# Sixteen experts sorted over 1024 tokens instead of 512, with 24 blocks a pass and a step table

**Profiler page.** How to read it: one execution, slowest core, us unless ns; L and a number is a source line. 1 busy time by engine, 2 the same in 40 slices (tenths; PEclk the granted TensorE clock), 3 DMA queues, 4 the chain that set the end, 5 groups by cost and what they waited for, 6 DMA issues and landing times. The chain is left out here.

```text
span 4188.9 us, 86409 instructions
## 1 busy us (share of the span) xinstructions
PE 3204.4 (76%) x21516; PEld 2716.7 (65%) x21517; DVE 3177.1 (76%) x9424; ACT 2099.2 (50%) x6246; POOL 840.5 (20%) x1094
## 2 busy tenths in 40 slices
PE   1599999675767878788787878878787787878643
PEld 0487887574666766767676776767677676767522
DVE  5678678335014898888988788898888989788998
ACT  2557447121455646557464655746465564645311
POOL 7211011110323030311303031130312213021100
PEclk9999999885878988898888889889888898888655
DMA  4223323560633232333323233332323333221000
GB/s 166 78 93 115 121 88 115 194 218 21 177 85 102 74 93 74 89 88 85 97 73 90 69 89 87 85 96 79 88 73 90 86 84 95 72 76 47 8 3 3
DMA packets 294278, 373.41 MB, mean 89 GB/s; under 512 B 32636, under 2 KB 170127, under 8 KB 290640
## 3 DMA queue, kind: packets, MB, share of 16 engines
q1 hardware_dynamic: 270479, 317.05, 26.0%
q0 software_dynamic: 18752, 43.03, 3.4%
q10 hardware_dynamic: 4608, 8.39, 0.5%
HBM read 272.93 MB, written 95.42 MB: 88 GB/s over the span
## 5 line engine op out<-in xcount | busy, mean ns | idle before, releaser
L1943 DVE MATCH_REPLACE8 tow_work<-tow_best,tow_work 128x256 f32<-128x256 f32 (+1 forms) x1856 | 983.8, 537 | 0.0
L1937 DVE MAX8 tow_best<-tow_work 128x8 f32<-128x256 f32 (+1 forms) x1856 | 928.8, 541 | 18.9 <-issue 17.9
L1664 ACT ACTIVATE tow_hid<-tow_ps_h,tow_w1r 128x128 f32<-128x128 f32 x1984 | 546.6, 380 | 350.9 <-PE tow_ps_h L1364 338.3
L1364 PE MATMUL tow_ps_h<-tow_xs,tow_w1r 128*128 128x128 f32 x3968 | 618.5, 321 | 36.4 <-ACT tow_xs L1646 23.8
L1364 PEld LDWEIGHTS tow_ps_h<-tow_xs,tow_w1r 128*128 128x128 f32 x3968 | 585.9, 233 | 79.9 <-issue 41.5
L1390 PE MATMUL tow_ps_y<-w,tow_hid 128*128 x3968 | 532.4, 283 | 15.6 <-issue 11.7
L1390 PEld LDWEIGHTS tow_ps_y<-w,tow_hid 128*128 128x128 f32 x3968 | 488.3, 196 | 55.2 <-issue 48.5
L1281 POOL DMA_INDIRECT tow_yg<-scr_ys,tow_idx_back x256 | 251.0, 980 | 518.8 <-DMA scr_ys<-tow_ys 442.0
L1321 POOL TENSOR_SCALAR tow_pool_tmp<-tow_mv 128x4 f32<-128x4 f32 x16 | 3.6, 227 | 1457.5 <-DVE tow_mv L1914 1457.5
L1265 POOL DMA_INDIRECT scr_xs<-tow_xd,tow_idx_out x256 | 257.0, 1004 | 91.6 <-issue 74.9
L1765 ACT COPY tow_ch_t<-tow_ps_x 128x512 f32<-128x512 f32 (+1 forms) x192 | 101.8, 530 | 256.9 <-PE tow_ps_x L1503 253.8
(11 more groups left out here) (240 smaller groups left out, 6352.8 us busy)
## 6 DMA issues: line engine op xcount, KB each, us to landing
tow_w1r<-in_w1b SPq DMA_DIRECT2D x496, 258.0 KB, 3.0
att_rel_v<-in_pv SPq DMA_DIRECT2D x128, 256.0 KB, 2.9
tow_xr<-scr_xs SPq DMA_DIRECT2D x240, 128.0 KB, 2.2
scr_ys<-tow_ys SPq DMA_DIRECT2D x240, 128.0 KB, 1.9
att_xg<-scr_xt SPq DMA_DIRECT2D x64, 256.0 KB, 2.7
scr_o<-att_o_t SPq DMA_DIRECT2D x16, 1024.0 KB, 4.9
mix_og<-scr_o SPq DMA_DIRECT2D x16, 1024.0 KB, 6.5
w<-in_w POOLq DMA_DIRECT2D x1, 4608.0 KB, 17.9
```

The costliest lines, as they stand in the source:

```text
L1364: last = mm(ps_h[n % 2][:, col(c)], w1r[:, s % RING, b, col(c)], xs[:, s % 2, col(b)], start=True, stop=True)
L1664: last = nc.scalar.activation(hid[:, s % 2, c, b * P:(b + 1) * P], ps_h[n % 2][:, c * P:(c + 1) * P], ACT.Gelu, bias=w1r[:, s % RING, b, F ...
L1937: nc.vector.max(best[:, b, :], src[b]).then_inc(sm["found"], 1)
L1943: nc.vector.match_replace(work[:, b, 0:width], best[:, b, :], src[b], GONE).then_inc(sm["cleared"], 1)
```

**Old kernel.**

| what | value |
|---|---|
| time, median of 3 | 4188.05 us (4181.08 to 4189.33) |
| the profiled execution, its own time | 4190.97 us |
| its span | 4188.9 us |
| busy: PE / DVE / ACT / POOL | 3204.4 / 3177.1 / 2099.2 / 840.5 us |
| mean granted TensorE clock of the execution | 0.859 of full speed |
| L1943 and L1937, pattern selection, DVE | 983.8 and 928.8 us, 1856 instructions each |
| L1364 and L1390, expert matmuls, PE | 618.5 and 532.4 us, 3968 instructions each |
| L1265, scatter of rows, POOL | 256 issues, mean 1004 ns |
| L1281, gather of rows, POOL | 256 issues, mean 980 ns |

**Computes.**

```python
def _L0_ffn_ref(x, ...):                       # x: 8192 tokens x 128
    gate_probs = softmax(x @ gate_w.T)         # 16 experts
    top_v, top_i = top_k(gate_probs, 4)
    combine = einsum('tk,tke->te', softmax(top_v), one_hot(top_i, 16))
    for e in range(16):                        # 128 -> 512 -> 128
        routed += combine[:, e:e+1] * (gelu(x @ re_w1[e] + re_b1[e]) @ re_w2[e] + re_b2[e])
    shared = mean over 2 shared experts of the same form, with se_w1, se_b1, se_w2, se_b2
    return routed + shared

h = tokens(x)                                  # gather, add a bias, unit length
h = h + _L0_attn_ref(layernorm(h))
h = h + _L0_ffn_ref(layernorm(h))
h = h + _L1_attn_ref(layernorm(h))
h = h + _L1_ffn_ref(layernorm(h))              # top 64 of 512, top 128 of 256, top 64 of 512
```

**Modification.** Two groups (1024 tokens) are now sorted together: 4096 rows need at most 32 + 15 = 47 blocks, run as 48, 24 in each of two passes. The results of both passes are needed before either group can go on, so attention follows two passes behind and pattern selection three. The steps of a pass are no longer tied one pair of blocks to a step: a table (`MOE`) says at which of 19 steps which pair runs. The second biases are no longer added in `mix_phase`; the turned weights are stored, loaded again for each pass, and multiplied by the biases as one more matmul into the shared expert's sum. The scratch arrays are no longer filled with zeros in the token stage; GpSimd's queue copies rows of the token table into them during layer-0 attention.

```diff
-SLOTS = 32
+HALF = 24
+SLOTS = 2 * HALF
 ROWS = SLOTS * P
 # tokens_phase
-            nc.gpsimd.memset(blank[:, :], 0.0).then_inc(blank_done, 1)
-            for to in ("xs", "ys"):
-                for i in range(2 * ROWS // (16 * P)):
-                    sp.dma_start(scr[to][i * 16 * P:(i + 1) * 16 * P, :].rearrange("(p r) n -> p (r n)", p=P),
-                                 blank[:, :]).then_inc(blank_stored, 16)
 # attention0_phase, gpsimd
+            for to in ("xs", "ys"):
+                for lo in range(0, 2 * ROWS, ROWS // 4):
+                    pool.dma_start(scr[to][lo:lo + ROWS // 4, :], d["wt"][lo:lo + ROWS // 4, :]).then_inc(filled, 16)
 # mix_phase: tensor, after the ranking
-            turn_weights(0, 0)
-            with pe.Fori(1, HG) as gg:
-                for n, p in ((gg * 2 - 1, 1), (gg * 2, 0)):
-                    turn_weights(n, p)
-                    bias_terms(n - 1, 1 - p)
+            pe.wait_ge(comb_done, ONE + 1)
+            for n in range(G):
+                turn_weights(n)
 # mix_phase: scalar
+            nc.scalar.copy(comb_all[:, :, 0:E], keep["comb"][:, :, :]).then_inc(comb_done, 1)
+            for n in range(G):
+                p = n % 2
+                act.wait_ge(c_ready, ONE + n + 1)
+                if n >= 2:
+                    act.wait_ge(c_stored[p], ONE + 16 * (n // 2))
+                nc.scalar.copy(comb_t[:, p].rearrange("p t n -> p (t n)"),
+                               ps_t[p][0:E + 2, :]).then_inc(c_copied, 1)
+                act.wait_ge(c_copied, ONE + n + 1)
+                act.dma_start(scr["ct"][n], comb_t[:, p].rearrange("p t n -> p (t n)")).then_inc(c_stored[p], 16)
 # mix_phase: vector
-                nc.vector.tensor_tensor(keep["h1"][:, t, :], ps_y[p][:, :].rearrange("p (t n) -> p t n", t=QT),
-                                        keep["h1"][:, t, :], ALU.add).then_inc(b_added, 1)
 # tower_phase
-    NB = QT * TOP + E - 1
-    BS = (NB + 1) // 2
+    NB = HALF
+    BS = NB // 2
     S = BS + SH
+    LAST = 18
+        MOE = {0: (0, 1), 1: (2,), 2: (3,), 4: (4,), 6: (5,), 7: (6,), 9: (7,), 11: (8,), 12: (9,), 13: (10, 11),
+               15: (12,), 17: (13,)}
+        FLUSH = {14: BS - 1, LAST: S - 1}
 # sync: start of the tower, and what a block waits for
-            for s in range(LEAD):
-                block_step(0, s)
-            tokens(1)
+            for j in range(1, 4):
+                tokens(j)
+                if j == 2:
+                    for s in range(LEAD):
+                        block_step(0, s, 0)
-                wait_rows(sp, cst, sm["sent"], k + 1)
+                wait_rows(sp, cst, sm["sent"], pair * 2 + 2)
 # gpsimd: a gather waits for both passes of its pair
-                    wait_apart(pool, cst, y_stored[i], j * (16 * (BS // RING)) + 16 * (BS // RING))
+                    wait_apart(pool, cst, y_stored[i], (pair + 1) * (16 * 2 * (BS // RING)))
 # tensor: shared expert's sum, and the passes (scalar and vector alike)
+                    if j == 0:
+                        mm(ps_y[s % 2][:, col(t)], ct[:, col(t)], b2[:, :], start=True, stop=False)
             one_pass(0, None, None)
-            one_pass(1, 0, None)
-            with pe.Fori(1, G // 2 - 1) as kk:
+            one_pass(1, None, None)
+            one_pass(2, 0, None)
+            one_pass(3, 1, 0)
+            with pe.Fori(2, G // 2 - 1) as kk:
                 for k in (kk * 2, kk * 2 + 1):
-                    one_pass(k, k - 1, k - 2)
-            one_pass(G - 2, G - 3, G - 4)
-            one_pass(G - 1, G - 2, G - 3, False)
+                    one_pass(k, k - 2, k - 3)
+            one_pass(G - 2, G - 4, G - 5)
+            one_pass(G - 1, G - 3, G - 4, False)
+            one_pass(None, G - 2, G - 3)
             one_pass(None, G - 1, G - 2)
             one_pass(None, None, G - 1)
```

More of the change, by code:

```diff
@@ L665, in mix_phase @@
         all_ones = sb("all_ones", [P, P])
-        ring = sb("ring", [P, G, E])
+        run = sb("run", [P, GP, QP, E])
+        total = sb("total", [P, GP, E])
+        ring = sb("ring", [P, GP, E])
         edge = sb("edge", [P, 1])
         edge_i = sb("edge_i", [P, 1], I32)
[L669 to L676, removed]
+        held = sb("held", [P, GP * E], I32)
+        held2 = sb("held2", [P, GP * E], I32)
+        padded = sb("padded", [P, GP * E])
+        upto_e = sb("upto_e", [P, GP * E])
+        first = sb("first", [P, GP * E])
+        passed = sb("passed", [P, GP, E])
+        n_passed = sb("n_passed", [P, GP])
+        owner = sb("owner", [P, GP], I32)
         ps_y = [ctx.enter_context(nc.psum_tensor(f"mix_ps_y{i}", [P, W4], F32)) for i in range(2)]
@@ L784, in logits, with turn_weights @@
                 last.then_inc(l_ready, 1)
-            def turn_weights(n, p):
-                pe.wait_ge(c_copied, ONE + before(n))
-                pe.wait_ge(comb_done, ONE + n + 1)
+            def turn_weights(n):
+                if n >= 2:
+                    pe.wait_ge(c_copied, ONE + n - 1)
                 for t in range(QT):
-                    last = nc.tensor.transpose(ps_t[p][0:E + 2, t * P:(t + 1) * P], comb_now[:, p, t, :],
+                    last = nc.tensor.transpose(ps_t[n % 2][0:E + 2, t * P:(t + 1) * P], comb_all[:, n * QT + t, :],
                                                cst["ident"][:, :])
                 last.then_inc(c_ready, 1)
[L794 to L800, removed]
             pe.wait_ge(w_in, ONE + 16)
@@ L818, in _ @@
             pe.wait_ge(l_copied, ONE + G)
-            pe.wait_ge(restart_done, ONE + 10)
+            pe.wait_ge(restart_done, ONE + 11)
             pe.wait_ge(chosen_done, ONE + 1)
[L821 to L829, removed]
-            last.then_inc(ranked, 1)
-            turn_weights(0, 0)
-            with pe.Fori(1, HG) as gg:
-                for n, p in ((gg * 2 - 1, 1), (gg * 2, 0)):
-                    turn_weights(n, p)
-                    bias_terms(n - 1, 1 - p)
-            turn_weights(G - 1, 1)
-            bias_terms(G - 2, 0)
-            bias_terms(G - 1, 1)
+            flat = lambda x: x[:, :, :].rearrange("p t e -> p (t e)")
+            for b in range(2):
+                c = slice(b * W4, (b + 1) * W4)
+                nc.tensor.matmul(ps_l[b][:, :], before_me[:, :], flat(above)[:, c], start=True, stop=False)
+            pe.wait_ge(summed, ONE + QP)
+            for b in range(2):
+                c = slice(b * W4, (b + 1) * W4)
+                nc.tensor.matmul(ps_l[b][:, :], all_ones[:, :], run[:, :, :, :].rearrange("p g q e -> p (g q e)")[:, c],
+                                 start=False, stop=True)
+            last = nc.tensor.matmul(ps_n[:, 0:GP * E], all_ones[:, :], flat(total), start=True, stop=True)
+            last.then_inc(ranked, 1)
+            pe.wait_ge(comb_done, ONE + 1)
+            for n in range(G):
+                turn_weights(n)
         @block.scalar
@@ L865, in _ @@
                 nc.scalar.activation(flat(upto), flat(upto), ACT.Exp).then_inc(exp_done, 1)
[L866 to L871, removed]
+            act.wait_ge(keep["comb_kept"], ONE + 1)
+            act.wait_ge(restart_done, ONE + 11)
+            nc.scalar.copy(comb_all[:, :, 0:E], keep["comb"][:, :, :]).then_inc(comb_done, 1)
+            for n in range(G):
+                p = n % 2
+                act.wait_ge(c_ready, ONE + n + 1)
+                if n >= 2:
+                    act.wait_ge(c_stored[p], ONE + 16 * (n // 2))
[3 more added lines that the diff above has]
+                act.dma_start(scr["ct"][n], comb_t[:, p].rearrange("p t n -> p (t n)")).then_inc(c_stored[p], 16)
         @block.gpsimd
@@ L979, in _ @@
             v.wait_ge(chosen_done, ONE + 1)
+            of_tile = above[:, :, :].rearrange("p (g q) e -> p g q e", q=QP)
+            nc.vector.tensor_copy(run[:, :, 1, :], of_tile[:, :, 0, :]).then_inc(summed, 1)
+            for q in range(2, QP + 1):
+                v.wait_ge(summed, ONE + q - 1)
+                nc.vector.tensor_tensor(run[:, :, q, :] if q < QP else total[:, :, :], run[:, :, q - 1, :],
+                                        of_tile[:, :, q - 1, :], ALU.add).then_inc(summed, 1)
             nc.vector.tensor_tensor(upto[:, :, :], prob[:, :, :], rows(best[:, :, 0]), ALU.subtract).then_inc(less_top, 1)
@@ L1125, in after_first, with rows_of, owner_of @@
             return not isinstance(k, int) or k > 0
-        def blocks(s):
-            return (0, 1) if 2 * s + 1 < NB else (0,)
         def landed(k, s):
-            per_pass = sum(1 + len(blocks(i)) for i in range(s % RING, BS, RING))
-            return ONE + 16 * (k * per_pass + sum(1 + len(blocks(i)) for i in range(s % RING, s + 1, RING)))
+            return ONE + 16 * 3 * (k * (BS // RING) + s // RING + 1)
+        def rows_of(k, s):
+            return (k % 4) * (HALF * P) + 2 * s * P
+        def owner_of(k, s, b):
+            return owner[0:1, ds((k % 2) * (HALF * G // 2) + k // 2 + (2 * s + b) * (G // 2), 1)]
         def unit(u):
```

(143 more changed lines are left out.)

122 lines of the change are left out of this document (53 added, 69 removed).

**Predicted.** VectorE was taken to bound the tower's passes, with 165 us near the floor. Tower 165 us less, second send 25 more, bias chain 20 less, fill 10 more with a few back: net about 145 less, 4045 us (3985 to 4130).

**Outcome.** New time over old: 1.010, so slower.

The changed kernel took 4227.7 us (median of 4; 4224.81 to 4231.26) against 4187.16 for the kernel before: a ratio of 1.010, 95% interval 1.0082 to 1.0117. The forecast was 4045 us. It is slower by about 40 us, though 7 of 31 expert blocks a pass are gone.

What follows compares the result with a forecast made beforehand.

Steps and rivals of the forecast that it cites:

- a steady pass: Tower, full passes with expert blocks: would shorten from 183.3 to 169 us, thirteen of them.
- VectorE's waits for attention's results: Tower, each full pass: 17 us of short waits for TensorE, of which about 14 would go.
- the first pass: Tower's start: an expert-only pass of about 75 us instead of 98, its first block some 25 us later.
- the copied fill: Layer-0 attention's start: scratch fill copied from memory may cost 10 us; dropping it from the token stage returns a few.
- bias tail: After routing: the bias chain from 990 to 1034 us goes, turning and storing weights takes perhaps half, saving about 20.
- The step that failed: Tower: 7 of 31 blocks leave a pass, none at steps 5, 8, 10; about 14 of 17 us of waits go.
- The forecast's own counter-case: Tower: waits belong to attention's own round trips, passes stay near 182 us, about 4215 us; chance of slower 0.07.
- the longer pipeline: Tower: rows for two groups are gathered before the first result, adding one pass; 13 × 13 us more if passes stay.
- the second scatter: Tower's start: the first block also waits for a second send, 16 scatters at about 1 us with a reload, some 25 us.
- The two early passes: Tower, after its first pass: a second expert-only one of about 75 us and one with attention of about 150.
- the tails: Tower's end, passes without expert blocks: two of 165 us and one of 142.

**Why the prediction was wrong.**

**The main cause: a steady pass did not get shorter.** The forecast took a full pass from 183.3 to 169 us, thirteen times; it measured 182.4 on average over the thirteen. That accounts for nearly all of the miss of 183 us (13 × 13.4 = 174). VectorE's waits for attention's results fell only from 17 to 15.1 us a pass, and its wait for the shared expert grew by 2.2. Since the change also makes the pipeline one pass longer, a pass that keeps its length makes the tower longer: from the end of its first pass on, 3052.8 us against 3036.3. The rest of the 40 us by which the kernel got slower is the first pass, 25 us longer; the later logits (36 us, most of it the copied fill) and the shorter bias tail (37) cancel.

**The step that failed: taking 7 of 31 blocks from a pass, and leaving three of its steps without any, would remove about 14 of VectorE's 17 us of waits.** The first half of the argument was sound: VectorE's 157 us of work are nearest to filling a pass, its waits were for attention's results, and expert matmuls standing among attention's work in the in-order queues made most of them. But those waits go by where the pairs stand, and three pairs stayed in their place. With eight more blocks a pass left out outside the attention steps, a steady pass kept its length to a tenth of a microsecond a pass (2191.8 against 2191.7 us for twelve). With no block left out, but the three pairs at steps 6, 7 and 9 of the table moved ahead to step 4 and back to step 11 (and that of step 4 to step 3), the attention waits fell from 15 to 2.3 us a pass, the pass to 172.4 and the whole kernel to 4084.8 us, 2.6% faster than before. I had named steps 5, 8 and 10 as the ones that make scores and are free of pairs. By the kernel, scores are made in steps 5 to 8 and values in 7 to 10, so I passed over 6, 7 and 9, where pairs stayed. In that stretch of a pass, from the first score maximum to the last division of the values, TensorE was busy for 44 us and VectorE for 37, so VectorE's share of a whole pass was the wrong guide there; with the pairs moved TensorE was busy for 35. Moving them also took their work off ScalarE's queue, and no run says which of the two queues weighed more.

**What I left out: the clock.** Among the attention steps 5 to 10 the change did halve the pairs (six, then three), and that should have shown. But TensorE, with fewer matmuls between its waits, was granted 0.72 of full speed there instead of 0.83, and the pairs that stayed took up to twice as long (3.78 instead of 1.95 us for a pair's first layer, the same 16 matmul records). With matmuls that nobody reads put into the gaps, the clock returned to 0.84, and the stretch, 52.2 us before and 50.5 after the change, became 45.9. By these rows I estimate that fewer pairs were worth some 6 us a pass, and that the lower clock took back 4.6 of them. The clock alone is no limit: with the pairs moved away the stretch ran at 0.54, nearly all of it at the lower of the two levels, 1.2 GHz, and took 39.0 us. The Trainium skill, "TensorE: Matmul & The Clock Gate", section "HAM oscillation — how this bites in real kernels", tells of waits that let the clock drop, so that each following phase starts slow; the trace agrees in one place, where after a wait of 4.08 us a group of eight matmuls took 3.49 us and the next such group 1.99.

**The forecast's own counter-case came true, with the wrong reason.** It said that passes would stay near 182 us and the longer pipeline show, about 4215 us, and put that down to attention's own round trips. Those are not the limit: without pairs among them attention's scores and values leave 2.3 us of waits a pass, and its end 3.8. That the number came so near was luck as well: the fill and the first pass cost more than I allowed, the bias tail and the second pass less. I gave the slower side 0.07, though one argument carried the whole gain.

**The fill: some 30 us where I allowed 10.** Copying 12.6 MB within memory kept the DMA engines 90 to 98% busy from 140 to 180 us, and attention's first load of 256 KB, queued by then, landed after 38.8 us; such a load usually takes 2.7. Attention's first matmul came at 184.0 instead of 152.7 us, 35 us more when counted from the token stage's end, which came 3.9 us sooner. With the zeros stored in the token stage again it came at 152.6, and the kernel took 4198.6 us, 29 less. The Trainium skill, "DMA: Bandwidth & Descriptors", section "Queues, rings and completion order", says that a DMA engine takes turns between the queues with work; the trace fits, but shows only the outcome: 1.5 KB of bias took 27.6 us to land beside the copies, and some 2 us otherwise.

**The rest came near, but for the first pass.** The bias tail gave 37 us, where I forecast 20. The tower's first block came 25 us later relative to the tower's start, as forecast for the second scatter; but from there the first pass took 82 us, as long as with 31 blocks, 9.5 of them a wait of TensorE for weights that the sync queue issued only after the next group's scatter. The pass ended 25 us later, where I had about 2. The two early passes took 64.8 and 145.9 us (forecast 75 and 150), and the tails 164 and 142 (165 and 142).

**What to carry to other kernels.**

Where one engine bounds a pass and waits for short results of another, ask which instructions stand ahead of those results in the in-order queues; here, work taken from elsewhere in the pass was worth nothing, and moving three pairs was worth more than deleting four. Compare the engines' busy time over the stretch with the waits, and not over the whole pass. When work is taken from TensorE, look at the granted clock of the stretch that remains: what stays may take twice as long. Bulk traffic put at a stage's start, on a queue of its own, was not hidden here, where the stage's first loads shared the DMA engines with it.

**What was not expected of the hardware.**

Added matmuls made the kernel faster: 11 unread ones a pass raised the granted clock of the steady stretch from 0.81 to 0.87 and took 75 us off its twelve passes. And the copies held up the transfers of another queue: a 512 KB load of the sync queue, issued at 145.7 us beside the copies, landed after 39.9 us, where the same load took 4.6 us before.
